# Four banks for scores and for maxima, new durations in the planner, and another order of the opening

## The diff under test

RING goes from 3 to 4, and with it the number of outstanding score and maximum tiles that the planner allows; the bf16 scratch tile of VectorE's maxima, which had RING buffers, gets two. Six durations in the planner's model are replaced. Of a transposed normalized chunk, ScalarE now drains both halves before it rounds either, and VectorE subtracts after that. In the opening the gates' four VectorE steps move ahead of the transposes of chunk 1, the second "mod" product moves behind the first maximum rows, and the maxima and maximum rows of the first round move ahead of the query projections of chunk 1. The gates' temporaries move to other tiles.

```diff
-RING = 3
+RING = 4
+SCRATCH = 2
 ...
-            busy = width if step[5] < local(step[1]) else width + 80
+            busy = width if step[5] < local(step[1]) else width + 8
 ...
-            self.done[("oT", GROUPS * c + g)] = self.on_dve(CHUNK, ready)
-            self.on_dve(CHUNK // 2, self.dve + DVE_LATENCY)
+            self.done[("oT", GROUPS * c + g)] = self.on_dve(1.26 * CHUNK, ready)
+            self.on_dve(1.7 * CHUNK // 2, self.dve + DVE_LATENCY)
 ...
-            done = self.on_act(1.1 * D, ready)
+            done = self.on_act(2.06 * D, ready)
 ...
             if what in ("xT", "hT"):
-                bank = self.on_act(1.1 * CHUNK, done)
-                self.done[("h", what, c, n)] = self.on_dve(CHUNK, self.on_act(CHUNK, self.act))
+                bank = self.on_act(1.26 * CHUNK, done)
+                if n == DH - 1:
+                    for k in range(DH):
+                        self.done[("h", what, c, k)] = self.on_dve(CHUNK, self.on_act(1.14 * CHUNK, self.act + 100 - 100 * k))
 ...
-                bank = self.done[("relu", c, n)] = self.on_act(1.1 * CHUNK, done)
+                bank = self.done[("relu", c, n)] = self.on_act(1.26 * CHUNK, done)
 ...
-    intro += stats("xn1", 1) + fill("mod", 0, 2)[1:] + fill("gate", 0, B) + [("middle", "q", 0, 1)] + fill("xT", 1, DH) + [("gates",)]
-    intro += fill("kv", 1, 1)
-
-    begin = maxima(0, 0) + [("negmax", 0, 0), ("maxrows", 0, 0)]
-    begin += fill("q", 1, 1) + [("middle", "kv", 1, 0), ("split", "up"), ("middle", "q", 1, 0)]
+    intro += stats("xn1", 1) + fill("gate", 0, B) + [("gates",), ("middle", "q", 0, 1)] + fill("xT", 1, DH)
+    intro += fill("kv", 1, 1) + maxima(0, 0) + [("negmax", 0, 0), ("maxrows", 0, 0), ("split", "up")]
+
+    begin = fill("mod", 0, 2)[1:] + fill("q", 1, 1) + [("middle", "kv", 1, 0), ("middle", "q", 1, 0)]
     begin += fill("q", 1, DH)[1:] + fill("v", 1, 1) + [("middle", "q", 1, 1)]
 ...
-        scratch = sb("scratch", [P, RING, CHUNK], BF16)
+        scratch = sb("scratch", [P, SCRATCH, CHUNK], BF16)
 ...
-        gate_sign, gate_abs = relu[:, 0:B, :], relu[:, B:2 * B, :]
+        gate_sign, gate_abs = relu[:, MT - B:MT, :], gate[:]
 ...
-                    wait_drained(act, what, c, n)
-                    nc.scalar.activation(h_parts[0][:, n, :], hT[:, n, :], ACT.Copy).then_inc(s_h_hi, 1)
+                    if n == DH - 1:
+                        for k in range(DH):
+                            wait_drained(act, what, c, k)
+                            nc.scalar.activation(h_parts[0][:, k, :], hT[:, k, :], ACT.Copy).then_inc(s_h_hi, 1)
 ...
-                        wait_past(dve, s_max_free, n - RING + 1)
+                        wait_past(dve, s_max_free, n - SCRATCH + 1)
 ...
-                    dve.wait_ge(s_h_hi, hs.at(step))
-                    nc.vector.tensor_tensor(h_parts[1][:, n, :], hT[:, n, :], h_parts[0][:, n, :].bitcast(F32),
-                                            ALU.subtract).then_inc(s_h, 1)
+                    if n == DH - 1:
+                        for k in range(DH):
+                            dve.wait_ge(s_h_hi, hs.at(fill_end(what, c, k)))
+                            nc.vector.tensor_tensor(h_parts[1][:, k, :], hT[:, k, :], h_parts[0][:, k, :].bitcast(F32),
+                                                    ALU.subtract).then_inc(s_h, 1)
 ...
                 elif what == "gate":
                     pe.wait_ge(s_rep, 1)
+                    for half in range(2):
+                        pe.wait_ge(s_wmod[half], DMA)
```

More of the change, by code:

```diff
@@ L980, in _ @@
                         wide = (i + 1) * P
-                        wait_past(dve, s_max_free, n - RING + 1)
+                        wait_past(dve, s_max_free, n - SCRATCH + 1)
                         wait_apart(dve, s_max_ready, maxes.at(step))
-                        nc.vector.tensor_tensor_reduce(scratch[:, n % RING, 0:wide], psum[:, bank, 0:wide],
+                        nc.vector.tensor_tensor_reduce(scratch[:, n % SCRATCH, 0:wide], psum[:, bank, 0:wide],
                                                        causal[:, CHUNK - wide:], 1.0, NEG, ALU.add, ALU.max,
```

## The computation

```python
mod = (silu(c) @ wmod).reshape(2, 6, 1, 256)
sa, ca, ga, sb, cb, gb = (mod[:, n] for n in range(6))
ga = (2 * (ga >= 0) - 1) * maximum(abs(ga), 0.25)
gb = (2 * (gb >= 0) - 1) * maximum(abs(gb), 0.25)
h = layernorm(x) * (1 + ca) + sa
q, k, v = h @ wq.T, h @ wk.T, h @ wv.T
att = softmax(causal(q @ k.T / 4))          # 16 heads, 4 groups
x = x + ga * (att @ v) @ wo.T
h = layernorm(x) * (1 + cb) + sb
x = x + gb * (relu(h @ W1 + b1) @ W2 + b2)
```

## Baseline

| | before |
|---|---|
| measured, median of three | 1145.49 us (1145.07 to 1146.15) |
| the profiled execution's own time | 1144.76 us |
| span of its profile | 1143.0 us |
| TensorE (PE) busy | 1067.4 us, 93% |
| VectorE (DVE) busy | 869.3 us, 76% |
| ScalarE (ACT) busy | 758.1 us, 66% |
| GpSimd (POOL) busy | 194.2 us, 17% |
| mean granted clock of TensorE | 0.981 |

### Its profile

How to read it: one execution, slowest core, us unless ns; L and a number is a source line. 1 busy time by engine, 2 the same in 40 slices (tenths; PEclk the granted TensorE clock), 3 DMA queues, 4 the chain that set the end, 5 groups by cost and what they waited for, 6 DMA issues and landing times.

```text
span 1143.0 us, 38026 instructions
## 1 busy us (share of the span) xinstructions
PE 1067.4 (93%) x16128; PEld 570.6 (50%) x16128; DVE 869.3 (76%) x2298; ACT 758.1 (66%) x1567; POOL 194.2 (17%) x351
## 2 busy tenths in 40 slices
PE   6588999999999999999989989999999999999978
PEld 5343455644455444545545545564445554444455
DVE  3799978988879999783586867898887999887020
ACT  5356666388774778777775467648877567877941
POOL 4342221112110102101141142111211001010020
PEclk9798999999999999999999999999999999999999
DMA  9600040002200002100123205000220000000000
GB/s 274 96 3 2 5 68 2 22 21 47 26 2 12 30 3 50 23 2 2 40 38 36 77 15 71 3 21 2 49 25 2 12 12 2 2 3 2 2 20 19
DMA packets 32378, 32.77 MB, mean 29 GB/s; under 512 B 4560, under 2 KB 31440, under 8 KB 32208
## 3 DMA queue, kind: packets, MB, share of 16 engines
q1 hardware_dynamic: 31664, 29.81, 13.4%
q10 hardware_dynamic: 544, 0.53, 0.1%
HBM read 10.10 MB, written 4.19 MB: 13 GB/s over the span
## 4 chain that ended last, share of the span: by engine, by line
PE 73%; ACT 13%; DVE 4%; issue 3%; POOL 1%; DMA 1%; SPq 0%; DVEq 0%; POOLq 0%; ACTq 0%
PE psum L1102 45%; PE psum L1141 18%; ACT probs L910 8%; PE psum L1108 4%; PE psum L1109 3%; PE psum L1110 3%; ACT xn L918 2%; DVE row_max L978 2%; ACT hT L950 1%; ACT h_part L953 1%; DVE scratch L983 1%; DMA q_stack<-part 1%; ACT o_sb L928 1%; POOL probs L880 0%; DVE stats L1010 0%
## 5 line engine op out<-in xcount | busy, mean ns | idle before, releaser
L910 ACT ACTIVATE probs<-psum 128x512 f32<-128x512 f32 (+3 forms) x1280 | 597.5, 541 | 259.9 <-PE psum L1102 256.7
L978 DVE TENSOR_REDUCE row_max<-psum 128x1 f32<-128x512 f32 x768 | 499.1, 684 | 42.2 <-PE psum L1102 39.8
L1102 PE MATMUL psum<-k_stack,q_stack 96*32 96x512 bf16 (+3 forms) x5120 | 403.8, 353 | 10.0 <-DVE row_max L983 2.5
L1102 PE MATMUL psum<-q_stack,k_stack 98*32 98x512 bf16 (+3 forms) x5120 | 394.2, 352 | 15.7 <-issue 5.5
L1141 PE MATMUL psum<-probs,values 128*32 128x512 f32 (+3 forms) x2560 | 296.7, 533 | 10.5 <-POOL probs L880 5.3
L983 DVE CUSTOM_DVE_ANT_0 scratch<-psum,causal 128x128 bf16<-128x128 f32 (+3 forms) x512 | 242.1, 483 | 69.7 <-issue 52.8
L1102 PEld LDWEIGHTS psum<-k_stack,q_stack 96*32 96x32 bf16 x5120 | 146.1, 97 | 198.5 <-issue 55.2
L1102 PEld LDWEIGHTS psum<-q_stack,k_stack 98*32 98x32 bf16 x5120 | 150.1, 97 | 172.7 <-ACT probs L910 36.7
L880 POOL TENSOR_SCALAR_AFFINE_SELECT probs<-probs 128x256 f32<-128x256 f32 x256 | 103.9, 408 | 756.5 <-ACT probs L910 754.3
L1102 PE MATMUL psum<-wdown_g,relu 128*32 128x256 f32 x2048 | 131.1, 379 | 0.0
L1141 PEld LDWEIGHTS psum<-probs,values 128*32 128x32 f32 x2560 | 78.7, 111 | 61.0 <-ACT probs L910 11.6
(11 more groups left out here) (85 smaller groups left out, 573.6 us busy)
## 6 DMA issues: line engine op xcount, KB each, us to landing
q_stack<-part SPq DMA_DIRECT2D x96, 128.0 KB, 4.7
xs<-x SPq DMA_DIRECT2D x8, 512.0 KB, 3.8
out<-xs SPq DMA_DIRECT2D x16, 256.0 KB, 2.2
k_stack<-part SPq DMA_DIRECT2D x48, 64.0 KB, 3.0
wdown_g<-w_down SPq DMA_DIRECT2D x2, 1024.0 KB, 10.3
relu<-w_mod SPq DMA_DIRECT2D x1, 1024.0 KB, 7.9
probs<-w_up SPq DMA_DIRECT2D x1, 1024.0 KB, 10.5
relu<-w_mod ACTq DMA_DIRECT2D x1, 512.0 KB, 5.6
```

The costliest lines, as they stand in the source:

```text
L910: nc.scalar.activation(probs[:, u % PROBS, h, first:], psum[:, bank_of[step], first:], ACT.Exp, scale=SCALE).then_inc(s_exp, 1)
L978: nc.vector.tensor_reduce(to, psum[:, bank, :], AX_X, ALU.max).then_inc(s_max_free, 1)
L1102: last = nc.tensor.matmul(to[slices(t, VW)], w[:, slices(t, VW)], moving, start=start, stop=stop, skip_group_check=True)
```

## A guess before measuring

TensorE was taken to bound most of the span, and a chain of VectorE's first maxima, rows, DMA and first scores the opening. About 6 us from the opening and 1 us from the steady part gave 1138.5 us, range 1131 to 1144.

## On the chip

Slower: a run takes 0.54% more time than it did.

The changed kernel took 1152.72 us (median of 12 runs, 1149.82 to 1154.66); the kernel before, run beside it, took 1146.15 us. The ratio is 1.0054, with a 95% interval of 1.0042 to 1.0067: slower by about 6 us.

The account below looks back on a forecast made before the run.

Parts of the forecast that it names:

- The first rows earlier by 3.5 us: Opening: with gates in VectorE's pause and chunk 1's subtractions off the maxima, the first rows are copied about 3.5 us earlier.
- The pause of 5.80 us: Opening: VectorE's idle time before 28.93 us, into which the gates were to move.
- The queue of SyncE: Opening: the first rows' DMA ahead of nine query issues saves 2.5 us of queue and some 2.5 us to the scores.
- About 5 us of TensorE work behind the rows, of which 3 us hide in the DMA's wait, and first scores near 45 us: Opening: second mod product and chunk 1's query projections behind the first rows; first scores some 8.5 us earlier, net gain 6 us.
- VectorE's gains before 55 us last: Behind the opening VectorE is full (19.45 of 20 us from 70 to 90), so what it wins earlier should last.
- 1 us gained in the steady part, with scatter: Steady part: fourth tile and better durations only take idle time, some 22 us in 500; 1 us gained, several us scatter.
- Small waits: Steady part: TensorE's idle time to be won, such as 5.1 us waiting for exponentials over the whole span.
- Draining both halves first costs 0.4 us at two exposed places: Draining both halves of a chunk before rounding costs about 0.4 us at each of two exposed places.
- The strongest way to the other side, fills that wait for banks among four tiles: Steady part: four tiles crowd seven banks, losing 10 us, giving 1149 us; chance of slower by over 0.2% was 0.08.

## Review

### Why the prediction was wrong

The forecast was a gain of 7 us (1138.5 us): 6 us from the opening and 1 us from the steady part. The change made the kernel 0.54% slower, 1152.72 us. The main cause against that forecast is the opening: put alone into the kernel before, it made it 0.49% slower (interval 0.32% to 0.66%), 5.6 us lost where 6 us won were forecast.

Two steps of the forecast for the opening failed. The TensorE work behind the first maximum rows was put at about 5 us, of which 2 us would delay the first scores; 9.45 us passed between the rows and the scores. And the transfers of the query projections, which now stand in SyncE's queue ahead of the second maximum rows, were put at nothing: they made TensorE wait 4.82 us. By the ends of the rounds in the two profiles, the changed kernel was 0.97 us ahead after the first round, where 6 us were forecast, and 4.56 us behind after the second.

A second loss, larger than that of the opening, was hidden by a gain. Three places at which a VectorE product runs beside GpSimd's addition of the bias (a meeting) cost 0.74%, 8.5 us: a wait that keeps the two apart took the ratio from 1.0054 to 0.9980. What is left of the change without these meetings and with the old opening, that is the fourth tile, the new durations with the order that they give, and the new order of draining, gains 0.79%, 9 us (ratio 0.9921). The three parts sum to 1.0042 against the measured 1.0054, which is within their intervals.

**The first rows earlier by 3.5 us.** Wrong, they came 0.61 us earlier (44.71 against 45.32 us). The gates (four VectorE steps on their factors) did move ahead, but VectorE was then busy with them until 31.02 us, and chunk 1's low parts (what VectorE gets by subtracting the rounded part, and what the key product of chunk 1 needs) ran at 30.93 us and not at 28.93. TensorE idled for 5.39 us ahead of that product and not for 2.48, and its granted clock from 30 to 35 us was 0.50 where it had been 1.00: the product ran from 31.76 to 34.66 us, before from 29.76 to 31.97. One gate step, on two tiles in SBUF, took 2.06 us instead of 1.23 us while GpSimd's subtraction ran beside it. The pause of 5.80 us was read as free for 3.8 us of gates, without asking when its end was needed and when the gates' input is there: it came at 26.14 us, behind ScalarE's second copy.

**The queue of SyncE.** The forecast was that the rows' DMA would no longer stand behind nine transfers, which was to save 2.5 us in the queue and 2.5 us of transfer. Right as a mechanism: the DMA was issued 0.03 us after the copy and not 2.55 us. The size of the second part is borne out too, at the second rows: from issue to scores it is 2.1 us where no such transfers are ahead and 5.8 us where they are. But for the first scores the DMA was not what ended last any more.

**About 5 us of TensorE work behind the rows, of which 3 us hide in the DMA's wait, and first scores near 45 us.** This term was mis-sized most. TensorE takes its steps in the order of the list, and the whole of the second mod product and both query projections stands ahead of the first scores. The kernel after between the first rows and the first scores, a stretch of its busy times (the granted clock, 0.50, is the third number from the end) and its timeline:

```profile
45.00:50.00 5.00, 5.00 (x23) 4.57 (x20) 1.38 (x8) 0.00 (x0) 0.00 (x0) 0.50 0.01 2
...
45.24 3.57 PE L1184 MATMUL psum<-silu,relu 128*128 128x2 f32 x16
...
48.67 0.77 PE L1114 MATMUL psum<-h_part,wq 128*128 128x512 f32 x1
...
54.30 0.46 PE L1211 MATMUL psum<-ident,vT 64*128 64x64 f32 x4
```

From 45.24 to 54.69 us that is 9.45 us. The mod product and the two projections alone take about 8 us of it, where 5 were forecast; some products for maxima and the transposes of the values fill the rest, and were not in the sum. If the first rows need no more than the 2.1 us of the second rows in the kernel before (an estimate), they were there near 47.1 us, so about 7.6 us were exposed and not 2. One reason is the clock. The same stretch and the same products in the kernel before:

```profile
20.91 1.95 PE L1178 MATMUL psum<-silu,relu 128*128 128x2 f32 x16
...
35.68 0.50 PE L1108 MATMUL psum<-h_part,wq 128*128 128x512 f32 x1
...
45.00:50.00 5.00, 2.74 (x41) 1.87 (x41) 4.20 (x21) 0.00 (x0) 0.00 (x0) 0.50 1.09 143
```

The mod product took 3.57 us after and 1.95 us before, where TensorE ran at 2.4 GHz. Ahead of 45.24 us TensorE had idled in pieces for more than half of the time since 26 us, waiting for VectorE's low parts and maxima. The granted clock from 45 to 50 us is 0.50 in the kernel before too, so the price of the moved work could be read there. In that kernel the two query projections ran from 32.34 and from 35.68 us, at full clock, while VectorE was busy with the gates and the first maxima; moving them behind the rows left pauses of TensorE in front and put the work where the scores wait for it. The planner knows none of this: it prices the mod product at 0.47 us and a query projection at 1.38 us, where the first one took 2.9 us (48.67 to 51.58).

**What was left out of the sum.** The projections' results go to q_stack by DMA, and SyncE issues its DMAs in the order of the list. Nine of these transfers had stood ahead of the first rows; now they stand ahead of the second rows. The second rows are copied at 61.01 us before and at 61.47 us after. The timeline of the kernel before at that place, copy, issue and then scores:

```profile
61.01 0.21 DVE L1003 COPY neg_rows<-psum 32x128 bf16<-32x128 bf16 x1
...
61.25 0.65 SPq L786 DMA_DIRECT2D q_stack<-neg_rows  x1
...
63.39 0.40 PE L1102 MATMUL psum<-q_stack,k_stack 98*32 98x512 bf16 x4
```

And that of the kernel after:

```profile
61.47 0.21 DVE L1007 COPY neg_rows<-psum 32x128 bf16<-32x128 bf16 x1
...
63.49 0.66 SPq L788 DMA_DIRECT2D q_stack<-neg_rows  x1
...
69.25 1.04 PE L1108 MATMUL psum<-q_stack,k_stack 98*32 98x512 bf16 x8 [4.82 <-DMA q_stack<-neg_rows]
```

From copy to scores it is 2.4 us before and 7.8 us after: 1.8 us of it in SyncE's queue, and the rest in the transfer, 5.8 us from issue to scores where 2.1 us were enough. The queue's delay was moved by one round and not removed, and VectorE, which was busy for 12.99 of the 15 us from 55 to 70 before, idles for 5.10 us with TensorE. A wait of 4.50 to 5.07 us for the second rows stands in the traces of all four kernels with the rows moved ahead; in the four without, the waits for such rows come to 0.6 or 1.2 us in the whole span. With the gates and the mod product at their old places and the rows alone moved ahead, the loss against the old opening was 0.26% by the midpoints, of 0.47% for the whole new opening. The intervals overlap, so how the loss splits between the rows' new place on the one side and the early gates with the late mod product on the other stays open.

**VectorE's gains before 55 us last.** The step was that VectorE is full behind the opening, so that what it wins there stays won. It worked the other way: VectorE's time was lost, and was not made up (the new opening alone costs 5.6 us over the whole kernel). VectorE is busy for 8.25 us from 40 to 55 and 10.48 us from 55 to 70, where it had 9.03 and 12.99 us.

**1 us gained in the steady part, with scatter.** With the old opening put back alone the ratio was 1.0007, so the number came near by luck: it is the difference of a gain of 9 us and a loss of 8.5 us. "Small waits" were taken to be worth only their own length. Each of the three meetings brings TensorE a wait of about 2 us, and behind it the granted clock falls, to 0.62 and 0.70 in the two stretches of 5 us behind the first; that one moved the end of its round by 4.2 us (309.38 against 305.15 us with the meeting taken out).

The Trainium skill, "SBUF — State Buffer", section "Who interferes with whom", says that a VectorE instruction with two SBUF inputs contends with a GpSimd instruction that reads SBUF. It calls the ports that they share an exclusive lock, and says that the order of issue decides which one is blocked. This trace agrees: GpSimd's addition began first, at 268.85 us, the product began at 269.35 us and ended at 271.49 us, 0.29 us after GpSimd's end at 271.20, and it took 0.42 us when kept apart.

**Draining both halves first costs 0.4 us at two exposed places.** Near enough at one place, short at the other: TensorE's wait ahead of the first key product grew by 0.7 us (1.56 to 2.26), and that ahead of the feed-forward products at the end by 0.4 us (1.87 to 2.30). It is a small part of the total.

**The strongest way to the other side, fills that wait for banks among four tiles.** The time came out on that side (1149 us was named), but not by this: with four tiles, the old opening and no meetings the kernel is faster than before. TensorE did wait for banks at the three meetings, but for banks whose maxima came late behind GpSimd. Which of the fourth tile, the new durations and the order of draining gives the 9 us was not tried.

### What to carry to other kernels

A queue that is issued in the order of a list has no free place in front: when a step is moved ahead, follow what it passed to its new place, and see which wait it meets there. Read a pause together with the time at which its end is needed, and price work that is moved into a stretch by the granted clock that the trace shows there. When a planner's new order gives nothing, look for instructions that take several times their usual time. Here one wait that keeps two engines apart was worth 8.5 us in one order and nothing in another.

### What the runs showed of the hardware that was not expected

- The clock fell around a single wait of 1.83 us: TensorE was busy for 4.45 us from 265 to 270 us with a granted clock of 1.00, the wait stands at 270.2 to 272.02 us, and the granted clock was 0.62 from 270 to 275 us and 0.70 from 275 to 280 us. With the wait gone, in the kernel with the meeting taken out, it was 1.00 in both.
- The opening's clock is not the same from run to run. With the same steps up to the first key product of chunk 1, the changed kernel with the old opening had a granted clock of 0.96 and 0.70 from 20 to 30 us in one profile, and 1.00 in the profile with GpSimd's wait added; that product started at 33.66 and 30.56 us. So a profile of one run can mislead by 3 us in the opening; its cost is taken from the ratios, and the times read in the opening's timelines are those of one run each. The windows of the two profiles, the first with the lower clock:

```profile
25.00:30.00 5.00, 5.00 (x19) 4.08 (x19) 0.00 (x0) 0.78 (x2) 0.00 (x0) 0.70 1.05 167
```

```profile
25.00:30.00 5.00, 2.56 (x16) 2.08 (x14) 0.28 (x1) 3.87 (x7) 1.15 (x1) 1.00 1.15 149
```
